# Fourteen batches of an attention and FP4 feed-forward kernel: a register loop written out with constants

**Profile.** The page is one execution under the profiler, slowest core; times in us unless marked ns, Lnnn a source line. Parts: engine busy times, 40 slices in busy tenths (PEclk is TensorE's granted clock), DMA queues, the critical chain, the costliest instruction groups (busy, mean ns, idle before and its releaser), DMA issues.

```text
span 1945.7 us, 42571 instructions
## 1 busy us (share of the span) xinstructions
PE 1820.7 (94%) x12700; PEld 1311.4 (67%) x12700; DVE 1615.3 (83%) x5197; ACT 901.9 (46%) x1833; POOL 1103.7 (57%) x799
## 2 busy tenths in 40 slices
PE   8667999999999999999999999999999999999997
PEld 3234677676776767677776767677676767677766
DVE  7868879888898988888997988888897988889763
ACT  3024454454635445453545445463545445363542
POOL 3434746565664746465674756466574656566563
PEclk8777999999999999999999999999999999999999
DMA  5343223232223333232322323222332323322211
GB/s 170 117 123 89 64 74 108 65 105 73 77 74 83 108 73 95 65 103 70 93 76 73 107 75 95 73 82 71 99 90 73 107 62 103 77 78 74 63 56 33
DMA packets 138566, 165.35 MB, mean 85 GB/s; under 512 B 19758, under 2 KB 100655, under 8 KB 138453
## 3 DMA queue, kind: packets, MB, share of 16 engines
q1 hardware_dynamic: 138458, 164.30, 30.5%
HBM read 127.85 MB, written 36.41 MB: 84 GB/s over the span
## 4 chain that ended last, share of the span: by engine, by line
PE 60%; DVE 15%; issue 12%; POOL 6%; ACT 3%; DMA 3%; SPq 1%; DVEq 0%; ACTq 0%; POOLq 0%
PE ps L767 11%; PE ps L758 11%; PE ps L699 8%; PE ps L716 4%; PE ps L622 3%; PE ps L609 3%; PE ps L656 3%; PE ps L595 3%; POOL Pr L1174 3%; PE ps L672 2%; PE ps L731 2%; PE ps L652 2%; DVE st L956 2%; DVE nmax L1035 2%; DMA QS<-q_bias_parts 2%
## 5 line engine op out<-in xcount | busy, mean ns | idle before, releaser
L1174 POOL TENSOR_TENSOR Pr<-Pr,Tz 128x768 f32<-128x768 f32 (+2 forms) x384 | 478.2, 1275 | 248.5 <-ACT Pr L831 244.6
L1035 DVE CUSTOM_DVE_ANT_0 ps<-ps,future 128x512 f32<-128x512 f32 (+3 forms) x1024 | 474.6, 516 | 51.2 <-issue 50.9
L831 ACT ACTIVATE Pr<-ps 128x384 f32<-128x384 f32 x512 | 243.8, 489 | 352.7 <-PE ps L656 348.6
L622 PE MATMUL ps<-KS,QS 108*128 108x512 bf16 (+3 forms) x1024 | 218.3, 304 | 32.5 <-DVE nmax L1035 23.9
L758 PE MATMUL ps<-catT,w 128*128 128x256 f32 x1024 | 237.8, 380 | 0.7 <-ACT catT L894 0.7
L767 PE MATMUL ps<-w,gT 128*128 128x256 f32 x1024 | 232.9, 381 | 0.9 <-ACT gT L911 0.9
L1065 DVE SCALAR_TENSOR_TENSOR Pr<-ps,Tz 128x512 f32<-128x512 f32 x256 | 175.2, 684 | 54.7 <-ACT ps L820 46.7
L820 ACT ACTIVATE ps<-ps 128x512 f32<-128x512 f32 x256 | 150.4, 588 | 139.9 <-PE ps L652 138.4
L767 PEld LDWEIGHTS ps<-w,gT 128*128 128x128 f32 x1024 | 190.8, 190 | 25.7 <-ACT gT L911 1.3
L758 PEld LDWEIGHTS ps<-catT,w 128*128 128x128 f32 x1024 | 189.6, 190 | 26.3 <-ACT catT L894 0.9
L716 PE MATMUL ps<-wdT,hqT 128*128 128x256 f32 x768 | 178.0, 381 | 0.7 <-ACT hqT L870 0.7
(11 more groups left out here) (226 smaller groups left out, 3252.0 us busy)
## 6 DMA issues: line engine op xcount, KB each, us to landing
Tz<-kernel_rows SPq DMA_DIRECT2D x256, 256.0 KB, 3.5
KS<-k_parts SPq DMA_DIRECT2D x32, 384.0 KB
QS<-q_parts SPq DMA_DIRECT2D x64, 192.0 KB
hY<-in_x SPq DMA_DIRECT2D x19, 512.0 KB, 4.8
xn<-in_x SPq DMA_DIRECT2D x17, 512.0 KB, 3.5
out<-y SPq DMA_DIRECT2D x15, 512.0 KB, 3.0
q_parts<-q_sp SPq DMA_DIRECT2D x16, 384.0 KB, 3.1
k_parts<-k_sp SPq DMA_DIRECT2D x16, 384.0 KB, 2.4
```

What stands on the lines that cost most here:

```text
L622: ins = mm(o, QS[0:KROWS, 2 * p + e, it * P:(it + 1) * P], KS[0:KROWS, p, 0:n], start=True, stop=True)
L831: inc(af(Pr[:, p % 4, e, at:at + wd], src[:, 0:wd], ACT.Exp), "a_exp")
L1035: ins = v.tensor_tensor_reduce(o, o, future[:, S - n:S], -1.0, 3e38, ALU.add, ALU.min, nmax[:, 2 * pl + e, it:it + 1])
L1174: ins = g.tensor_tensor(a, a, Tz[:, p % 2, :, P * j:P * j + PAST[j]], ALU.mult)
```

**Old kernel.**

| | before |
|---|---|
| time of the profiled execution | 1947.52 us |
| its span | 1945.7 us |
| instructions in the trace | 42571 |
| mean granted TensorE clock | 0.976 |
| TensorE busy (matmul) | 1820.7 us, 94% |
| VectorE busy | 1615.3 us, 83% |
| GpSimd busy | 1103.7 us, 57% |
| ScalarE busy | 901.9 us, 46% |
| from one batch of the loop to the next (`DVE st L956` at 923.12, 1033.67 and 1144.22) | 110.55 us |
| DMA | 138,566 packets, 165.35 MB |

**Task.**

```python
x = L0_attn_x                      # (16, 512, 256) f32
xn = _layernorm(x, axis=-1)
s = attention_block(xn)            # 16 heads of 16, kernel-weighted causal softmax, out_w, LN, gelu FFN 256-1024-256, LN
g = _silu(fp4_block(xn))           # fp4_quant_dequant before each product: gate/up (704, 256), down (256, 704)
x = x + s * g
return x
```

**Modification.** Each engine's program calls the emitter of `mid` fourteen times with a Python integer instead of once with a register inside a hardware loop. The order of steps, the tiles and the values waited for stay as they are.

```diff
         def program(steps, eng):
             steps(eng, "head", PARTS["head"])
-            with eng.Fori(1, B - 1) as b:
+            for b in range(1, B - 1):
                 steps(eng, "mid", dict(mid=b))
             steps(eng, "end", PARTS["end"])
```

**Forecast.** TensorE was taken to bound the loop; 14 x (0.05 for the jump + 0.1 for register arithmetic - 0.05 for fetching) = 1.4 us off, plus a little for edges, gave 1944 us, range 1934 to 1955.

**After the run.** About level: a run takes 0.38% less time than it did.

The changed kernel takes 1940.59 us (median of 12 runs, 1933.54 to 1942.63) against 1946.26 us before (12 runs, 1944.94 to 1950.67). The ratio of the means is 0.9962, with a 95% interval of 0.995 to 0.9974: faster by 5 to 10 us. That is small, a quarter to half of a per cent, but clear of the noise.

The account below looks back on a forecast made before the run.

Parts of the forecast that it names:

- The bound: In the batch loop: TensorE sets the time, and its idle 2.9 us a batch, 41 us over fourteen, caps the gain.
- The register arithmetic in front of waits: In front of waits and addresses: mostly worked out while engines are busy, so removing it saves 0.1 us a batch.
- "issue" totals: Idle time without a releaser: 50.9 us on VectorE before the masking line, 40.8 us on the value product's weight load.
- The jump back: At the boundary between batches: no bubble seen on TensorE, so removing the loop's jump saves 0 to 0.1 us a batch.
- The fetch of the written-out code: In the instruction queues: the loop body is fetched fourteen times, charged at about 0.05 us a batch.
- the surprise I feared on the slow side: In each batch: a fetch arrives late behind score-operand loads, an engine stands still about 1 us, 14 us in all: 1960 us.
- edges: Outside the summed loop terms: a little more time off, given no size of its own, before the forecast of 1944 us.
- my likeliest case: For the whole kernel: a time within 0.2% of the one before, given a chance of 0.42.

**Why the prediction was right in its range and wrong in its steps.**

**The bound.** I said that TensorE bounds the loop, and that its idle time, 2.9 us in a batch, is the ceiling. The gain of 0.74 us a batch stayed well under it. Over eight batches TensorE's idle time is 3.20 us a batch before and 2.74 us after, with as many matmuls, and none of the gain came from TensorE's own program: with TensorE alone written out a batch still takes 110.55 us.

**The register arithmetic in front of waits: the step that failed.** I gave it 0.1 us in a batch, since "the sequencers work these out while their engine is busy". The main cause of the measured gain is just this work. With VectorE alone on constants a batch is 0.27 us shorter, with ScalarE alone 0.37 us (0.20 of it away from the boundary), with GpSimd and SyncE added to ScalarE 0.05 us more: at least 0.27 + 0.20 + 0.05 = 0.52 of the 0.74 us, all of it away from the place where the loop jumps back. In the rows read here the sequencer does work ahead, but only from the start of the operation in front. Before `muld`, a masked product on VectorE, three register instructions stand about 0.1 us apart behind an operation of 0.17 us, so `muld` started 0.30 us after that operation's start; with constants it is 0.11 us. The Trainium skill, "Perfetto Trace Analysis", section "Sequencer Loop", has the sequencer push engine instructions into a queue and start control instructions in its own microcode. By that rule a register instruction takes the sequencer's own time, and the trace agrees: 32 to 46 ns for each.

**Why the rows misled.** I read two "issue" totals (50.9 us on VectorE, 40.8 us on weight loads) and a stretch in which VectorE ran its masking without a gap, and took both as a sign that register work is hidden. The issue totals are 51.1 and 40.7 us after the change, so they never held it. And I said that each masking operation of that stretch has such a wait: in 3.5 us of it, over operations of 0.3 to 0.7 us, VectorE's sequencer worked through two register instructions. The stretch held too little of this work to show what it costs. The lost time sat behind short operations and in the hand-offs between engines, 0.14 us in front of a copy of ScalarE and 0.19 us in front of `muld` (0.18 us of it reached TensorE's next transposes), partly where the profile names another engine as the releaser. The 9,300 instructions of the trace that are not busy time were on the page as a difference (42571 against 33229 in its first part) and could have been listed by line.

**The jump back.** I gave 0 to 0.1 us, as TensorE's transposes started before the group in front was over. On TensorE that was right: its own jump costs nothing. But right behind the transposes TensorE stood idle for 0.91 us, for want of ScalarE's copy, and there the path goes. I had the copy's row and read its 0.23 us of idle time as a wait for TensorE, and as its distance behind TensorE; it was ScalarE's own sequencer. The copy came 0.61 us behind the activation before it and comes 0.44 us behind it now. Two things lie in front of it: a pause of 0.21 us behind the jump back, and three register instructions that stand about 0.1 us apart. No run parts them, but the rows allow an estimate: 0.61 us less the pause is 0.40 us, 0.61 us less some 0.28 us of register instructions is 0.33 us, and both are under the 0.44 us that the copy takes with constants. By this estimate each alone would have been hidden, and only the two together cost the 0.17 us. A hardware loop of one turn around each batch, with constants and no jump taken back, cost nothing. VectorE's pause behind its jump is far longer, about 2.9 us in each batch, and cost nothing here: VectorE waits 2.94 us for TensorE at that place, and with ScalarE, GpSimd and SyncE written out two pauses of 3.8 us left their batches at 110.1 us too.

**The fetch of the written-out code.** I charged 0.05 us a batch, from one instruction queue of 0.70 MB; there is a second one, and together they moved 1.04 MB. After the change they moved 2.38 MB, and with TensorE's part of that alone (1.69 MB on its queue instead of 0.34) the period didn't move. The charge was nil, and the surprise I feared on the slow side, a late fetch in each batch, did not come.

**The sum.** I forecast 1.4 us off in the loop, and took another 1.1 us off for "edges" without a term; the loop gave 10.4 us, and the runs are 5.7 us apart in the median. The range of 1934 to 1955 us held the time because it was wide, not because the steps were right: my likeliest case was "no difference that matters", and the measured interval of 0.26 to 0.5% is a gain. The two profiled executions are 9.6 us apart in their spans. Their setups are alike (TensorE starts the first output product of the loop at 254.6 and 254.4 us). In the last batch of the changed kernel the granted TensorE clock was 0.5 (1.2 GHz) for 3.4 us, behind 1.28 us of idle time, and seven of twelve matmuls there took 631 instead of 379 ns each: 1.6 us. The same batch was as long in five of the six experiments and not in the sixth (ScalarE alone written out), so this comes and goes. The kernel before had the same 1.28 us idle and kept its clock. Why the medians are nearer to each other than these two executions was not traced. One candidate is the setup, which took from 247.9 to 256.2 us in eight profiles whose setup code is the same. That scatter is as large as the effect, and is why the periods in the traces say more here than the totals.

**What to carry to other kernels.**

A wait whose value is in a register is one or more further instructions on the sequencer, about 0.1 us each from start to start in front of `muld`; in these rows it is hidden only behind an operation that lasts longer. So count them in front of the operations that end a wait on the path, above all behind operations of 0.2 us and less, and on the helper engines rather than on the one that bounds the kernel. Here writing out ScalarE alone gave half of the gain (0.37 of 0.74 us a batch) and VectorE a third.

**What the runs showed that I had not expected.**

- A jump back over the body of one batch leaves ScalarE's sequencer idle for 0.21 us and VectorE's for about 2.9 us in each batch. VectorE's cost nothing, as VectorE waits there anyway; it is in no total of the page.
- A jump back over a body of seven batches cost some 3.7 us once, as much as the 0.42 us less in eight other batches had gained.
- TensorE sent 126 register instructions a batch through its sequencer at no cost; VectorE's 113 cost 0.27 us, and ScalarE's 91, with its jump, 0.37 us.
- VectorE's loop did not save instruction traffic: with VectorE alone written out the instruction queue q14 moved 0.46 MB, and 0.70 MB with the loop.
- A comparison with its branch is shown with 45 ns on ScalarE and 215 ns on TensorE (median of 14), and on TensorE none of it reached the path. On ScalarE the 0.21 us of pause come on top, and they are in no row:

```profile
L1632 PEldq COMPARE_BRANCH  x14: 83/215/243, 360.6 to 1798.6; - x14
```

The Trainium skill, "Advanced Engine Details and Errata", section "Control Flow Timing", gives about 108 ns for compare-and-branch; the two engines here lie on either side of it.
